# A Mamba tower on eight cores: softplus by one table function per chunk, B and C split by bit masks, the norm's gain rows moved

**Profile.** The page is one execution under the profiler, slowest core; times in us unless marked ns, Lnnn a source line. Parts: engine busy times, 40 slices in busy tenths (PEclk is TensorE's granted clock), DMA queues, the critical chain, the costliest instruction groups (busy, mean ns, idle before and its releaser), DMA issues.

```text
span 128.0 us, 2633 instructions; the slowest of 8 cores (126.4 to 128.0 us)
## 1 busy us (share of the span) xinstructions
PE 116.9 (91%) x914; PEld 83.1 (65%) x914; DVE 82.0 (64%) x219; ACT 67.0 (52%) x194; POOL 54.6 (43%) x85
## 2 busy tenths in 40 slices
PE   6999999998899999899999989989999999999970
PEld 2258768674886878488687858758675534648830
DVE  6616479984547999264799827379963479825121
ACT  3004889801776971367798046869802266408101
POOL 4001489934138994414899432489930000000000
PEclk9999999999999999999999999999999999999997
DMA  2874999100049299999999999994000000000000
GB/s 58 238 161 117 264 281 200 34 3 0 3 103 248 30 218 214 229 302 280 259 286 283 267 235 269 254 220 134 3 0 0 5 0 0 0 5 0 0 0 15
DMA packets 8068, 16.70 MB, mean 130 GB/s; under 512 B 1948, under 2 KB 4440, under 8 KB 8056
## 3 DMA queue, kind: packets, MB, share of 16 engines
q1 hardware_dynamic: 7256, 16.22, 51.1%
q10 hardware_dynamic: 800, 0.32, 1.3%
HBM read 16.49 MB, written 0.05 MB: 129 GB/s over the span
## 4 chain that ended last, share of the span: by engine, by line
PE 66%; issue 8%; DVE 8%; POOL 7%; ACT 5%; DMA 4%; DVEq 0%; POOLq 0%; ACTq 0%
PE psY L497 17%; PE psY L638 6%; POOL dtA L1123 5%; DMA tokw_sb<-in_tok_w_dram 4%; PE psZ L382 4%; PE psO L509 4%; PE psC L382 3%; PE psY L547 3%; DVE hs L893 3%; PE psX L418 3%; POOL hs L1132 2%; PE psB L618 2%; PE psC L618 2%; PE psO L372 2%; PE psX L434 2%
## 5 line engine op out<-in xcount | busy, mean ns | idle before, releaser
L497 PE MATMUL psY<-hs,ident 128*128 128x192 f32 x128 | 26.0, 343 | 0.8
L497 PEld LDWEIGHTS psY<-hs,ident 128*128 128x128 f32 x128 | 20.2, 189 | 6.1 <-POOL hs L1132 4.4
L715 ACT ACTIVATE dA<-dt,na_sb 128x60 f32<-128x60 f32 x72 | 18.2, 334 | 3.3 <-DVE dt L875 3.3
L1132 POOL TENSOR_TENSOR hs<-hs,Cb 128x384 f32<-128x384 f32 x20 | 19.5, 999 | 0.1
L1123 POOL TENSOR_TENSOR dtA<-dt,na_sb 128x384 f32<-128x384 f32 x20 | 16.6, 853 | 0.7 <-POOL BCs L1106 0.7
L547 PE MATMUL psY<-zeros 128*128 128x512 bf16 x41 | 12.9, 454 | 1.0 <-DVE zeros L954 1.0
L721 ACT ACTIVATE dA<-dtA 128x360 f32<-128x360 f32 x20 | 9.5, 496 | 2.5 <-POOL dtA L1123 2.5
L638 PE MATMUL psY<-wo_sb,hs 128*64 128x192 f32 x96 | 8.5, 329 | 0.0
L745 ACT ACTIVATE squares<-psO 64x192 f32<-64x192 f32 x3 | 1.0, 324 | 13.7 <-PE psO L509 13.7
L547 PEld LDWEIGHTS psY<-zeros 128*128 128x128 bf16 x41 | 4.3, 114 | 5.8 <-issue 3.0
L893 DVE TENSOR_TENSOR_SCAN hs<-dA,psX 128x384 f32<-128x384 f32 x8 | 7.6, 950 | 0.5
(11 more groups left out here) (185 smaller groups left out, 242.2 us busy)
## 6 DMA issues: line engine op xcount, KB each, us to landing
wo_sb<-in_wo_dram SPq DMA_DIRECT2D x8, 576.0 KB, 16.2
wia_sb<-in_wi_dram SPq DMA_DIRECT2D x8, 288.0 KB, 14.8
inw_sb<-in_in_w_dram SPq DMA_DIRECT2D x3, 576.0 KB, 6.5
bi_sb<-in_bi_dram SPq DMA_DIRECT2D x2, 768.0 KB
wib_sb<-in_wi_dram SPq DMA_DIRECT2D x16, 96.0 KB, 14.7
outw_sb<-in_out_w_dram SPq DMA_DIRECT2D x4, 288.0 KB, 4.0
xpw_sb<-in_xp_w_dram SPq DMA_DIRECT2D x4, 192.0 KB
wia_sb<-in_wi_dram SPq DMA_DIRECT2D x8, 96.0 KB, 14.8
```

Of the source, the lines that this page charges most:

```text
L497: mm = pe.matmul(y_in, ident[:, :], by_state(unit(hs, i), i)[:, :, n, :], start=False, stop=last, skip_group_check=True)
L715: a = act.activation(seqs(by_state(unit(dA, i), i)[:, c, n, :])[:, :, 1:T], seqs(dt[:, c, :])[:, :, 1:T], ACT.Exp, scale=na_sb[:, l, c, U0 ...
L1132: pool.tensor_tensor(by_state(unit(hs, i), i), by_state(unit(hs, i), i), Cb[:, U0[i]:U0[i] + n, :].unsqueeze(1).to_broadcast([128, C, n, N ...
```

**Old kernel.**

| | before |
|---|---|
| time, median of 3 | 129.95 us (129.61 to 130.52) |
| span of the profiled execution, slowest core | 128.0 us (cores 126.4 to 128.0) |
| granted TensorE clock, mean by core | 0.990 to 1.000 |
| busy: PE, PEld | 116.9 us (91%), 83.1 us (65%) |
| busy: DVE, ACT, POOL | 82.0 us (64%), 67.0 us (52%), 54.6 us (43%) |
| chain that ended last | PE 66%, issue 8%, DVE 8%, POOL 7%, ACT 5%, DMA 4% |

**Computes.**

```python
def _mamba_layer(x, inw, convw, convb, xpw, dtw, dtb, A_log, Dp, outw):
    xz = jnp.einsum('btd,ed->bte', x, inw)
    xin, z = jnp.split(xz, 2, axis=-1)
    ...                                   # causal convolution of 4 taps
    xc = jax.nn.silu(xc)
    dbl = jnp.einsum('bti,ei->bte', xc, xpw)
    dt, Bs, Cs = jnp.split(dbl, [DT_RANK, DT_RANK + D_STATE], axis=-1)
    dt = jax.nn.softplus(jnp.einsum('btr,dr->btd', dt, dtw) + dtb)
    A = -jnp.exp(A_log)
    dA = jnp.exp(jnp.einsum('btd,dn->btdn', dt, A))
    dBu = (dt * xc)[..., None] * Bs[:, :, None, :]
    # h = dA_t * h + dBu_t;  y = sum over n of h * C_t, step by step
    y = jnp.swapaxes(ys, 0, 1) + xc * Dp
    y = y * jax.nn.silu(z)
    return jnp.einsum('bti,ei->bte', y, outw)
for l in range(L):
    h = _mamba_layer(x, ...)
    x = _layernorm(h, ln_g[l], ln_b[l]) + residual
```

**Modification.**

- Softplus is now ScalarE's own function, one activation for each chunk of channels, each reading a PSUM bank of its own (`psX2`, `psY`, `psO`); its table is loaded after the gate's Silu, and the table of Exp and Ln after it. `u` is made by chunk too. The two TensorE additions and the three VectorE steps go.
- B and C are split by two bit masks and one subtraction on VectorE; the five GpSimd steps go.
- `x_proj` is one pass, and the matmuls of C's rows stand ahead of u's transposes.
- The copy of u's transposes goes from ScalarE to VectorE, and the copy of the gain from ScalarE, ahead of the decays, to VectorE, at the end of the layer before. The gain's matmuls stand in the norm in place of dummies (in the first two of three such places), in `psY`; the factor 512 goes into the exponent's bias.
- A's exponentials are split: layer 0's is made at the start of the kernel, with one more table load there, the rest at the end of layer 0.
- The orders of the units change, and units 3, 6 and 7 get their decays from ScalarE directly instead of 0, 4 and 7.
- In the router the index search and two comparisons with an iota go for comparisons of values and a short scan.

```diff
-DTA_ACT = (0, 4, 7)
+DTA_ACT = (3, 6, 7)
 PE_PAIRS = ((2, 3), (4, 5), (6, 7))
 CB_GROUPS = ((0, 1), (2, 3), (4,))
-ACT_ORDER = (("D", 0), ("V", 0), ("D", 1), ("K", 0), ("D", 3), ("K", 1), ("D", 5), ("D", 2), ("K", 2), ("D", 4),
-             ("D", 6), ("D", 7))
-DVE_ORDER = (("B", 0), ("B", 1), ("S", 0), ("S", 1), ("S", 3), ("S", 5), ("S", 2), ("C", 5), ("S", 4), ("S", 6),
-             ("C", 6), ("S", 7), ("C", 7))
-POOL_ORDER = (("A", 1), ("A", 3), ("A", 5), ("A", 2), ("C", 1), ("C", 3), ("A", 6), ("C", 2), ("C", 0), ("C", 4))
-PE_ORDER = (("P", 0), ("P", 1), ("P", 2), ("Y", 1), ("Y", 3), ("Y", 5), ("Y", 2), ("Y", 0), ("Y", 6), ("Y", 4),
-            ("Y", 7))
+ACT_ORDER = (("D", 0), ("K", 1), ("K", 2), ("D", 1), ("D", 5), ("K", 0), ("D", 4), ("D", 7), ("D", 2), ("D", 3),
+             ("D", 6))
+DVE_ORDER = (("B", 1), ("B", 0), ("V", 0), ("S", 0), ("S", 1), ("S", 5), ("S", 4), ("C", 5), ("S", 2), ("S", 7),
+             ("S", 3), ("C", 7), ("S", 6), ("C", 6))
+POOL_ORDER = (("A", 0), ("A", 1), ("A", 5), ("A", 4), ("A", 2), ("C", 1), ("C", 0), ("C", 4), ("C", 2), ("C", 3))
+PE_ORDER = (("P", 1), ("P", 0), ("P", 2), ("Y", 1), ("Y", 5), ("Y", 0), ("Y", 4), ("Y", 2), ("Y", 7), ("Y", 3),
+            ("Y", 6))
...
-BUSY = dict(tok=12, tok_T=1, in_first=2, x_proj=0, abs=2, softplus=0, uT=1, norm=3, in_proj=0, hT=13, logits=2)
+BUSY = dict(tok=12, tok_T=1, x_proj=0, norm=3, in_proj=0, hT=13, logits=2)
...
-        dt_in = psX2[:, 0:C * PAD].rearrange("p (c n) -> p c n", c=C)[:, :, 0:NTOK]
+        dt_bank = (psX2, psY, psO)
+        gain_in = psY[0:NTOK, 0:D]
...
                 def x_proj(l):
 
-                    for c in range(C - 1):
+                    for c in range(C):
+                        if c == C - 1:
+                            b_tokens(l, range(C - 1))
                         pe.wait_ge(xc_done, C * l + c + 1)
-                        pe.matmul(psB[:, 1, 0:PAD], xpw_sb[:, l, c, :], xc[:, c, :], start=(c == 0), stop=False,
-                                  skip_group_check=True)
-                    pe.wait_ge(xc_done, C * (l + 1))
-                    pe.matmul(psB[0:32, 1, 0:PAD], xpw_sb[:, l, C - 1, 0:32], xc[:, C - 1, :], start=False, stop=True,
-                              skip_group_check=True).then_inc(low_mm, 1)
-                    b_tokens(l)
-                    dt_proj(l)
-                    pe.matmul(psB[:, 1, 0:PAD], xpw_sb[:, l, C - 1, :], xc[:, C - 1, :], start=False, stop=True,
-                              skip_group_check=True).then_inc(bc_mm, 1)
+                        mm = pe.matmul(psB[:, 1, 0:PAD], xpw_sb[:, l, c, :], xc[:, c, :], start=(c == 0), stop=(c == C - 1),
+                                       skip_group_check=True)
+                    mm.then_inc(xp_mm, 1)
+                    b_tokens(l, (C - 1,)).then_inc(bT_mm, 1)
+
+                def b_tokens(l, chunks):
+
+                    for c in chunks:
+                        mm = pe.matmul(bT_out, xc[:, c, 0:NTOK], xpw_sb[:, l, c, 2 * NST + NB_DVE:3 * NST], start=(c == 0),
+                                       stop=(c == C - 1), skip_group_check=True)
+                    return mm
 
                 def dt_proj(l):
                     pe.wait_ge(dtlow_done, l + 1)
                     for c in range(C):
-                        mm = pe.matmul(psX2[:, c * PAD:(c + 1) * PAD], dtw_sb[:, l, c * 128:(c + 1) * 128],
-                                       dtlow[:, :], start=(c == 0), stop=False, skip_group_check=True)
-                    mm.then_inc(dt_mm, 1)
-
-                def b_tokens(l):
-
+                        if dt_bank[c] is psO:
+                            pe.wait_ge(BT_done, 2 * (l + 1))
+                        pe.matmul(dt_bank[c][:, 0:PAD], dtw_sb[:, l, c * 128:(c + 1) * 128], dtlow[:, :],
+                                  start=True, stop=True).then_inc(dt_mm, 1)
+
+                def u_transposes(l):
                     for c in range(C):
-                        mm = pe.matmul(bT_out, xc[:, c, 0:NTOK], xpw_sb[:, l, c, 2 * NST + NB_DVE:3 * NST], start=(c == 0), stop=(c == C - 1))
-                    mm.then_inc(bT_mm, 1)
-
-                def softplus_sum(l):
-
-                    pe.wait_ge(xabs_done, l + 1)
-                    pe.matmul(dt_in, ident[:, :], xabs[:, :, :], start=False, stop=False, skip_group_check=True)
-                    keep_busy(BUSY["softplus"])
-                    pe.wait_ge(lnw_done, l + 1)
-                    pe.matmul(dt_in, ident[:, :], lnw[:, :, :], start=False, stop=True,
-                              skip_group_check=True).then_inc(sum_mm, 1)
-
-                def u_transposes(l):
-                    pe.wait_ge(u_done, l + 1)
-                    pe.wait_ge(BT_done, 2 * (l + 1))
-                    if l < LAYERS - 1:
-                        pe.wait_ge(gain_done, l + 1)
-                    for c in range(C):
+                        pe.wait_ge(u_done, C * (l + 1) if c == 0 else C * l + c + 1)
...
                 def gain_rows(l):
 
-                    pe.wait_ge(BT_done, 2 * (l + 1))
                     if l == 0:
                         pe.wait_ge(ld_lngb, 16)
                     for k in range(2):
-                        mm = pe.matmul(psO[0:NTOK, k * DK:(k + 1) * DK], lngb_sb[:, l, k, 0:1].to_broadcast([DK, NTOK]),
+                        mm = pe.matmul(gain_in[:, k * DK:(k + 1) * DK], lngb_sb[:, l, k, 0:1].to_broadcast([DK, NTOK]),
                                        ident[0:DK, 0:DK], start=True, stop=True)
                     mm.then_inc(gain_mm, 1)
 
@@ -555,7 +534,7 @@
                 pe.wait_ge(zeros_set, 1)
                 keep_busy(BUSY["tok"])
                 tok()
-                keep_busy(BUSY["in_first"])
+                gain_rows(0)
...
                     keep_busy(BUSY["x_proj"])
                     x_proj(l)
-                    if l < LAYERS - 1:
-                        gain_rows(l)
-                    if l == LAYERS - 1:
-                        keep_busy(BUSY["abs"])
-                    softplus_sum(l)
+                    dt_proj(l)
+                    B_rows(l)
+                    C_rows(l)
+                    u_transposes(l)
                     y_skip(l)
-                    B_rows(l)
-                    u_transposes(l)
-                    C_rows(l)
                     for step, i in PE_ORDER:
                         dict(P=outer_pair, Y=y_sum)[step](l, i)
                     out_proj(l)
@@ -582,7 +557,10 @@
                         residual_transposes()
                     if l < LAYERS - 1:
                         residual_in(l)
-                        keep_busy(BUSY["norm"])
+                        if l + 1 < LAYERS - 1:
+                            gain_rows(l + 1)
+                        else:
+                            keep_busy(BUSY["norm"])
...
+                    act.preload_act_table_set("softplus")
+
+                def decay_rates(step):
+
+                    ls = (slice(0, 1), slice(1, LAYERS))[step]
+                    act.wait_ge(acap_done, step + 1)
+                    act.activation(ea_sb[:, ls, :, :], alog_sb[:, ls, :, :], ACT.Exp).then_inc(ea_done, 1)
+                    act.wait_ge(ea_done, step + 1)
+                    act.activation(na_sb[:, ls, :, :], ea_sb[:, ls, :, :], ACT.Copy, scale=-1.0).then_inc(na_done, 1)
+
+                def softplus(l):
+
+                    for c in range(C):
+                        act.wait_ge(dt_mm, C * l + c + 1)
+                        act.activation(dt[:, c, :], dt_bank[c][:, 0:NTOK], ACT.Softplus).then_inc(dt_done, 1)
                     act.preload_act_table_set("natural_log_exp_and_others")
 
-                def decay_rates():
-                    act.wait_ge(acap_done, 1)
-                    act.activation(ea_sb[:, :, :, :], alog_sb[:, :, :, :], ACT.Exp).then_inc(ea_done, 1)
-                    act.wait_ge(ea_done, 1)
-                    act.activation(na_sb[:, :, :, :], ea_sb[:, :, :, :], ACT.Copy, scale=-1.0).then_inc(na_done, 1)
-
-                def softplus(l):
-
-                    act.wait_ge(dt_mm, l + 1)
-                    act.activation(xabs[:, :, :], dt_in, ACT.Abs).then_inc(xabs_done, 1)
-                    act.wait_ge(xabs_done, l + 1)
-                    act.activation(zexp[:, :, :], xabs[:, :, :], ACT.Exp, scale=-2.0).then_inc(zexp_done, 1)
-                    act.wait_ge(zexp_done, l + 1)
-                    act.activation(lnw[:, :, :], zexp[:, :, :], ACT.Ln, bias=1.0).then_inc(lnw_done, 1)
...
-                def u_copy(l, i):
-                    act.wait_ge(uT_mm, l + 1)
-                    act.activation(uT[:, :, :], uT_out, ACT.Copy).then_inc(uT_done, 1)
...
-                def gain_copy(l):
-                    act.wait_ge(gain_mm, l + 1)
-                    if l > 0:
-                        act.wait_ge(cent_done, l)
-                    act.activation(gain_sb[:, :], psO[0:NTOK, 0:D], ACT.Copy, scale=ROOT_SCALE).then_inc(gain_done, 1)
...
```

(161 more changed lines are left out.)

9 lines of the change are left out of this document (4 added, 5 removed).

**Predicted.** One chain bounds each layer: projections, softplus, decays and scans, sums of y, norm. Four layers save 5.2 us, the router 0.1, the start is even, giving 124.7 us, range 122.6 to 127.2 us.

**After the run.** Slower: a run takes 2.3% more time than it did.

The changed kernel took 133.3 us (median of four runs, 131.61 to 133.58) beside 129.83 us for the kernel before, a ratio of 1.0227 with a 95% interval of 1.0162 to 1.0292: slower by 2.3% (by the interval 1.6% to 2.9%), where faster was forecast. In some runs the cores of one die are at a lower clock for a while: medians here are of all runs, ratios leave such runs out.

What follows compares the result with a forecast made beforehand.

Steps and rivals of the forecast that it cites:

- `dt` would be ready about 1.6 us earlier: Between low-rank projection and first scan: three softplus activations give `dt` near 38.7 us instead of 40.36, 1.6 us earlier.
- VectorE would be free near 40.6 us: Before the first scan: VectorE, with masks, chunked u, products with B and a copy added, is free near 40.6 us.
- the first scan start then, 1.35 us earlier: In each layer: the first scan, which began at 41.95 us before, starts about 1.35 us earlier.
- Each layer would gain about 1.3 us: End of each layer's sums, 51.41 us before: about 1.3 us earlier; four layers give 5.2 us.
- the work from the first scan to the end of the sums: Behind the first scan: scans, products with C and sums keep the same amount of work.
- The second table load of ScalarE: After softplus: a 1.28 us load ends near 39.95 us, and the first decay, one activation, near 40.45.
- The router gives 0.1 us: In the router: the change saves 0.1 us, beside 5.2 us from the four layers.
- the start is even: At the start of the kernel: taken as even, no gain or loss.
- The strongest way to the slower side: TensorE's gaps lose additions and dummies; its clock halves for parts of layers, costing 2 to 3 us each, near 134 us.
- The chance of a slower kernel: Whole kernel: slower by over 1% was given 0.06, within 1% 0.06, faster by over 1% 0.88.

**Why the forecast of a gain was wrong.**

**The main cause.** The change splits u = dt * xc into three VectorE instructions of 128x64, each with both inputs in SBUF, and lets GpSimd start its long row of 0.8 us products at the same moment. Two of the three u (all three in the first layer) then waited for a GpSimd instruction to end: 0.85 us at the median instead of 0.21. With u in one instruction and all else as changed, the kernel took 126.25 us instead of 133.3, 3.2% under the kernel before; with u in three but GpSimd started after it, 126.55 us. This is as the Trainium skill has it, "SBUF — State Buffer", section "Who interferes with whom": a VectorE instruction with two SBUF inputs contends with a GpSimd instruction that reads SBUF, and issue order decides which of them is blocked. The traces agree, with 0.21 us against 0.85 us for one u, and 0.36 against 0.98 us for u whole; where u whole came first, GpSimd's first product took 1.00 us instead of 0.84.

**The clock.** On the slowest core the four layers took 8.8 us more than with u in one instruction at full clock (95.79 against 87.02). The loss has two halves. At full clock on both sides, u in three pieces makes the four layers 1.46, 1.01, 1.01 and 1.01 us longer than u whole (22.89 less 21.43, 21.90 less 20.89, 24.82 less 23.81), 4.5 us together; that alone takes back most of the 5.1 us that u whole gains on the kernel before in the four layers (22.67 less 21.43, 22.17 less 20.89, 22.18 less 20.89, 25.08 less 23.81). The rest is TensorE's clock. While u waited, TensorE stood idle, 0.94 us in the later layers and in the first layer 1.74 us, as the idle time on this row of the slowest core shows:

```profile
18.20 1.55 PE L424 MATMUL psO<-ident,u 128*64 128x128 f32 x12 [1.74 <-DVE u L971]
```

In the first layer the clock fell to 0.50 behind this wait on seven of eight cores, and on none in the kernels with u in one instruction or with GpSimd started after it. At the starts of the second and third layers it fell on some cores, because the norm in which three dummy matmuls had bridged the gap now had the gain's matmuls only. Slowest core of the changed kernel, and below it the same place in the kernel before:

```profile
31.95 0.54 PE L498 MATMUL psY<-ident,lngb_sb 96*64 96x96 f32 x4
...
32.57 0.44 ACT L724 ACTIVATE rdiag<-dmask,root_col,lnv 64x64 f32<-64x64 f32 x1
...
33.15 0.35 PE L513 MATMUL psZ<-rdiag,cent 64*96 64x64 f32 x2 [0.66 <-ACT rdiag L724]
```

```profile
30.96 0.81 PE L547 MATMUL psY<-zeros 128*128 128x512 bf16 x3
...
32.17 0.35 PE L534 MATMUL psZ<-rdiag,cent 64*96 64x64 f32 x2 [0.40 <-ACT rdiag L756]
```

TensorE is idle for 0.66 us there; before it was 0.40 us. The slowest core had all three stretches, 1.19 + 1.54 + 1.55 = 4.3 us against the periods at full clock. With dummies put back in both places the kernel took 129.59 us (0.9981, 0.9952 to 1.0009); with those at the wait for u alone, the first layer's stretch was gone and the others stayed, 131.04 us; with those in the norm alone it was the other way round, 130.75 us. So the held-up u accounts for 4.5 us and the first stretch, and the missing dummies in the norm for the other two, which also stayed on two cores with u whole and on four with GpSimd started after u. The sum closes: from 128.0 us, 1.0 us less by the periods and an earlier start, 4.3 us more by the clock, is the measured span of 131.3. The Trainium skill, "TensorE: Matmul & The Clock Gate", section "What's actually happening", has it that activity releases a throttle between just these two levels, 1.2 and 2.4 GHz; the granted clock was 0.50 or 1.00 in the stretches read, which agrees.

**Point by point.** Times within a layer are counted from its first projection, at full clock, second to fourth layers.

- *`dt` would be ready about 1.6 us earlier.* Right: three softplus activations took 0.22 us each, the table load ahead of them was hidden, and `dt` was ready at 5.70 us instead of 7.43.
- *VectorE would be free near 40.6 us, 7.7 us into the layer, and the first scan start then, 1.35 us earlier.* This step failed. The scan began at 8.93 us, only 0.09 us earlier than before (9.02). The estimate of VectorE's free time had no term for what VectorE and GpSimd do to each other when they start together, though the same sum let GpSimd start 1.6 us sooner: the last u ended at 7.48 us, and at 6.08 with u in one instruction, where the scan began at 7.92. Before, u stood at 0.36 us because VectorE itself wrote `dt` and was ahead of GpSimd by 0.1 us.
- *Each layer would gain about 1.3 us, all of it ahead of the first scan.* The gain was 0.27 us at full clock as changed, and 1.28 us (22.17 less 20.89) with u in one instruction. That the second number meets the forecast is in part luck: the scan was then 1.10 us earlier and not 1.35, the work from the first scan to the end of the sums, which the forecast had as unchanged, was 0.27 us shorter (9.19 instead of 9.46), and the stretch behind the sums, with the norm, 0.09 us longer.
- *The second table load of ScalarE ends in time for a first decay ready near 40.45 us, 7.5 us into the layer.* Right: it was ready at 7.51, and the scan waited for VectorE.
- *The router gives 0.1 us and the start is even.* The router gave nothing measurable: it runs beside the experts' first matmuls, and from the first of these to the last instruction of the chain both kernels take 23.3 us. The start was even within its spread: the first projection began at 8.7 to 10.3 us on the eight cores before, at 8.9 to 9.9 after.
- *The strongest way to the slower side was a fall of TensorE's clock, 134 us.* This came, but as half of the loss; that the time, 133.3 us, lies so near 134 is luck. The price was put at 2 to 3 us a layer; on the slowest core it was 1.2 to 1.55 us in three layers, and on the others 0.2 to 1.55 us in one to three. The chance of a slower kernel, 0.06, was far too small: the change took dummies and the softplus additions out of TensorE's gaps, and I did not add up what idle time was left in them.

**What to carry to other kernels.**

Cutting a VectorE instruction with two SBUF inputs into pieces multiplies the times it can be caught by GpSimd: where GpSimd ran a row of instructions here, two or three of three pieces waited for one of them. Start such an instruction ahead of GpSimd, or have GpSimd wait for it; starting GpSimd 0.6 us later here still made a layer 0.9 us shorter. A change that takes matmuls out of TensorE's gaps, dummies included, is to be read for the clock on every core, since the time is that of the slowest, and one half-clock stretch cost up to 1.55 us here.

**What the runs showed of the hardware that was not expected.**

- When ScalarE's instruction released VectorE and GpSimd together, VectorE's u got in first in the second to fourth layers of all eight cores with u whole (0.36 us each); it lost only in the first layer, with another instruction in between (0.98 us).
- Bursts of GpSimd do not keep VectorE out for good: three u went through in 1.77 us while GpSimd's five products took 4.00 us, so a waiting VectorE instruction gets in between two of GpSimd's. GpSimd's products kept their 0.83 us meanwhile.
- The clock fell after idle times of TensorE far below a microsecond each (0.66 us in the norm beside shorter ones), on five of eight cores at one layer start and three at the next, and on none with 0.6 us of dummies put there.
- An exponential of 64x64 took 0.44 us with its bias read from a column and 0.35 us without, on the chain of every norm.
